# Block turns on VectorE and DMA in place of TensorE transposes

### What is the reference?

```python
h = tok(x, ...)                                  # [1, 2048, 64]
# attention, on the normed rows
q, k, v = qkv(layernorm(h))                      # 8 heads of 8
attn = softmax(q * scale @ k.T + bias[rel_idx])
h = h + (attn @ v) @ proj_w + proj_b
# slices, on the normed rows
x_mid, fx_mid = x @ W_x + b_x, x @ W_fx + b_fx   # 8 heads of 64
w = softmax((x_mid @ W_slice + b_slice) / temp)  # slice weights, 8 x 64 per token
token = (w.T @ fx_mid) / (w.sum(tokens) + 1e-5)
out_slice = softmax(q(token) @ k(token).T * SCALE) @ v(token)
h = h + (w @ out_slice) @ W_out + b_out
```

### What was edited?

The values bank is turned by VectorE in 32x32 blocks as it is read, divided in that form, and turned back in blocks into the rows that the projection takes (`proj_w` is packed in the matching order). The weight tiles of three spans are turned in 32x32 blocks by VectorE into `w_blocks`; 16 DMA transfers per span put the blocks in their places in `wT`. The tokens of a span thereby stand in another order in `wT`, which the last copies on ScalarE follow; the last span's weights are still turned by TensorE. The steps at which a post's pieces stand are moved.

```diff
-        POST_AT = [seg_ends[1], seg_ends[1] + 26, seg_ends[1] + 52]
-        TURN_OUT, ATT_AT, PROJ_AT, NORM_AT, X2_AT = 2, 4, 5, 6, 9
-        LOGITS_AT, MAX_AT, EXP_AT = (10, 12, 14, 16), (11, 13, 15, 17), (12, 14, 16, 18)
-        SUM_AT, TURN_AT = (13, 15, 17, 19), (18, 19, 20, 21)
-        SUMS_AT = (22, 24)
+        POST_AT = [seg_ends[1], seg_ends[1] + 26, seg_ends[1] + 50]
+        ATT_AT, PROJ_AT, NORM_AT, X2_AT = 2, 3, 4, 7
+        LOGITS_AT, MAX_AT, EXP_AT = (8, 10, 12, 14), (9, 11, 13, 15), (10, 12, 14, 16)
+        SUM_AT, BLOCK_AT = (11, 13, 15, 17), (13, 15, 17, 19)
+        SUMS_AT = (16, 20)
...
+            for j in range(SPANS - 1):
+                at = ENDED[j] * SPAN
+                sp.wait_ge(S["w_block"], 4 * (j + 1))
+                for i in range(4):
+                    for x in range(4):
+                        sp.dma_start(wT[32 * x:32 * x + 32, :, at + i * P:at + (i + 1) * P],
+                                     w_blocks[32 * i:32 * i + 32, x::4, :, :].rearrange("q a s p -> q a (s p)")
+                                     ).then_inc(S["wT_in"], 16)
...
-            def turn(j):
-
-                pe.wait_ge(S["osb_ok"], j + 2)
...
             def projection(j, b):
                 pe.wait_ge(S["aT_ok"], j + 1)
...
                 s = k % 4
                 if s == 0:
-                    pe.wait_ge(S["wT_ok"], k + 4)
+                    pe.wait_ge(S["slog_read"], k + 4)
+                pe.wait_ge(S["w_ok"], k + 2)
...
-                    if at == TURN_OUT:
-                        turn(j)
-                    if at == ATT_AT:
-                        att_turned(j, UNDER)
...
-                        if at == TURN_AT[s]:
-                            weights_turned(k, UNDER, k if s >= 1 else 0)
...
-                        pe.wait_ge(S["wT_ok"], 4 * c)
+                        pe.wait_ge(S["wT_in"], 16 * 16 * c)
...
-                    v.tensor_copy(osb[:, :], bank(PV_BANK)).then_inc(S["osb_ok"], 1)
+                    v.transpose(flat, bank(PV_BANK)).then_inc(S["osb_ok"], 1)
...
             def normalise(j):
...
+                o = rows_out[:, :, :].rearrange("p m (g r) -> p m g r", g=2)
+                link(v.reciprocal(rec[:, :, :], o[:, :, :, DH]))
+                v.tensor_tensor(att[:, :, :].rearrange("p m (g r) -> p m g r", g=2)[:, :, :, 0:DH], o[:, :, :, 0:DH],
+                                rec[:, :, :].unsqueeze(3).to_broadcast([P, SPAN // 32, 2, DH]), ALU.mult
+                                ).then_inc(S["att_norm"], 1)
+                dve.wait_ge(S["att_norm"], j + 1)
+                if j >= 1:
+                    dve.wait_ge(S["proj_mm"], j)
+                v.transpose(attT, att[:, :, :].rearrange("p m r -> p (m r)")).then_inc(S["aT_ok"], 1)
...
-            def weights_turned(k, b):
-                dve.wait_ge(S["w_T"], k + 1)
-                at = (4 * ENDED[k // 4] + k % 4) * P
-                v.tensor_copy(wT[:, :, at:at + P], bank(b).rearrange("p (a t) -> p a t", a=4)
-                              ).then_inc(S["wT_ok"], 1)
+            def weights_blocked(k):
+
+                j, s = k // 4, k % 4
+                dve.wait_ge(S["w_ok"], k + 1)
+                if j >= 1 and s == 0:
+                    dve.wait_ge(S["wT_in"], 16 * 16 * j)
+                v.transpose(w_blocks[:, :, s, :], wn[:, s, :]).then_inc(S["w_block"], 1)
...
-                cp(yT[:, pr, :], bank(3 + pr)).then_inc(S["y_ok"], 1)
+                cp(yT[:, pr, :].rearrange("q (s i p) -> q i s p", s=4, i=4),
+                   bank(3 + pr).rearrange("q (i s p) -> q i s p", i=4, s=4)).then_inc(S["y_ok"], 1)
```

More of the change, by code:

```diff
@@ L172, in tower @@
         xa = sb("xa", [P, TILES, V])
-        att = sb("att", [P, 4, P])
+        att = sb("att", [P, SPAN // 32, 32])
         turned = sb("turned", [P, T])
@@ L201, in tower @@
         osb = sb("osb", [P, SPAN])
+        rows_out = sb("rows_out", [P, SPAN // 32, 32])
+        w_blocks = sb("w_blocks", [P, 4 * 4, 4, 32])
         part_sum = sb("part_sum", [P, SPAN])
-        rec = sb("rec", [P, 4, HG, 2])
+        rec = sb("rec", [P, SPAN // 32, 2])
         Pg = prob[:, :, :, :].rearrange("p a b t -> p (a b t)")
@@ L243, in tower @@
         slow_step tail_step sq_ok sq_mm shift_val row_fixed fx_in qk2_mm qk2_ok gf_mm gf_ok fold2_mm fold2_ok
-        proj_read scores exp_done corner_done pv_done osb_ok att_T att_norm
-        a_T aT_ok proj_mm xa2_ok x2_T x2T_ok slog_mm slog_read sexp w_ok w_T wT_ok z_mm z_read
+        proj_read scores exp_done corner_done pv_done osb_ok rows_ok att_norm
+        a_T aT_ok proj_mm xa2_ok x2_T x2T_ok slog_mm slog_read sexp w_ok w_T w_block wT_in wT_ok z_mm z_read
         w_last z_rows z_T wx_ok fx_ok qv_mm qv_ok  sexp_sum zT_ok u_mm u_ok vof_mm vof_ok s_mm s_max s_exp s_T sT_ok m_mm m_ok
@@ L309, in post @@
             for j, start in enumerate(POST_AT):
-                if start < n <= start + 26:
+                if start < n <= start + 24:
                     return j, n - start
@@ L423, in _ @@
             nc.gpsimd.memset(xa[:, :, V - 1:V], 1.0).then_inc(S["zero_ok"], 1)
-            nc.gpsimd.memset(att[:, :, V + 1:P], 0.0).then_inc(S["zero_ok"], 1)
-            nc.gpsimd.memset(att[:, :, V:V + 1], 1.0).then_inc(S["zero_ok"], 1)
+            nc.gpsimd.memset(att[:, :, :], 0.0).then_inc(S["zero_ok"], 1)
+            pool.wait_ge(S["zero_ok"], 2)
+            nc.gpsimd.memset(att[:, :, DH:DH + 1], 1.0).then_inc(S["zero_ok"], 1)
             nc.gpsimd.memset(vals[:, :, :, VW:VM], 0.0).then_inc(S["ones_ok"], 1)
@@ L716, in values @@
                 t.then_inc(S["pv_done"], 1)
-            def turn(j):
-                pe.wait_ge(S["osb_ok"], j + 2)
[L721 to L727, removed]
             def att_turned(j, b):
                 pe.wait_ge(S["att_norm"], j + 1)
+                flat = att[:, :, :].rearrange("p m r -> p (m r)")
                 for s in range(4):
-                    t = tr(bank(b)[:, s * P:(s + 1) * P], att[:, s, :], ident)
+                    t = tr(bank(b)[:, s * P:(s + 1) * P], flat[:, s * P:(s + 1) * P], ident)
                 t.then_inc(S["a_T"], 1)
@@ L736, in projection @@
                 pe.wait_ge(S["aT_ok"], j + 1)
+                if j == 0:
+                    pe.wait_ge(S["v_ok"], SPANS)
+                elif j < SPANS - 1:
+                    pe.wait_ge(S["z_read"], j)
                 for s in range(4):
@@ L757, in weights_turned @@
                     pe.wait_ge(S["w_ok"], k + 1)
-                pe.wait_ge(S["slog_read"], 4 * (k // 4) + 4)
                 if last_read:
@@ L856, in tail @@
                 mm(bank(5)[0:DF, 0:DF], W["w_qT"], W["w_kT"], start=True, stop=True).then_inc(S["qk2_mm"], 1)
-                att_turned(c, 2)
                 projection(c, 3)
@@ L924, in tail @@
                 t.then_inc(S["s_mm"], 1)
-                weights_turned(4 * c + 2, 7, 4 * c + 1)
+                weights_turned(4 * c + 2, 7, 1)
                 keep_clock(4, 4)
@@ L930, in tail @@
                 t.then_inc(S["s_T"], 1)
-                weights_turned(4 * c + 3, 5, 4 * c + 2)
+                weights_turned(4 * c + 3, 5, 2)
                 pe.wait_ge(S["sT_ok"], 1)
@@ L942, in tail @@
                     if pr == 0:
-                        pe.wait_ge(S["wT_ok"], 4 * c)
+                        pe.wait_ge(S["wT_in"], 16 * 16 * c)
                     else:
-                        pe.wait_ge(S["wT_ok"], TILES)
+                        pe.wait_ge(S["wT_ok"], 4)
                     for a in range(4):
@@ L977, in _ @@
                     under(n)
-                turn(SPANS - 1)
                 tail()
@@ L993, in _ @@
                             slice_logits(4 * j + s, UNDER, 4 * j + s if s >= 1 else 0)
-                        for s in range(4):
-                            weights_turned(4 * j + s, UNDER, 4 * j + s if s >= 1 else 0)
                         for s in range(0, 4, 2):
                             slice_sums(4 * j + s)
+                att_turned(SPANS - 1, 2)
                 tail()
@@ L1254, in read_out @@
                 dve.wait_ge(S["pv_done"], seg_ends[j + 1])
-                if j >= 1:
-                    dve.wait_ge(S["att_T"], j)
+                flat = rows_out[:, :, :].rearrange("p m r -> p (m r)")
                 if ENDED[j] == SEGMENTS[0][0]:
@@ L1259, in read_out @@
                     v.tensor_tensor(osb[:, :], part_sum[:, :], bank(PV_BANK), ALU.add).then_inc(S["osb_ok"], 1)
+                    dve.wait_ge(S["osb_ok"], j + 2)
+                    v.transpose(flat, osb[:, :]).then_inc(S["rows_ok"], 1)
                 else:
-                    v.tensor_copy(osb[:, :], bank(PV_BANK)).then_inc(S["osb_ok"], 1)
+                    v.transpose(flat, bank(PV_BANK)).then_inc(S["osb_ok"], 1)
             def normalise(j):
[L1264 to L1272, removed]
+                if j == 0:
+                    dve.wait_ge(S["zero_ok"], 3)
+                dve.wait_ge(S["osb_ok"], j + 2)
+                if ENDED[j] == SEGMENTS[0][0]:
```

(25 more changed lines are left out.)

### What did one profiled run look like?

The page is one execution under the profiler, slowest core; times in us unless marked ns, Lnnn a source line. Parts: engine busy times, 40 slices in busy tenths (PEclk is TensorE's granted clock), DMA queues, the critical chain, the costliest instruction groups (busy, mean ns, idle before and its releaser), DMA issues.

```text
span 374.1 us, 6253 instructions
## 1 busy us (share of the span) xinstructions
PE 343.1 (92%) x2374; PEld 138.8 (37%) x2374; DVE 158.3 (42%) x539; ACT 286.3 (77%) x354; POOL 26.6 (7%) x35
## 2 busy tenths in 40 slices
PE   5878888799999999999998999999999999978994
PEld 5657777433332221212222213223222223136861
DVE  4646658963456430002445302445214254047541
ACT  1124566787789999999999899999899999924221
POOL 2630000000000000000012100022000031000200
PEclk9999999999999999999999999999999999999898
DMA  8900000011001121000000000000000000000002
GB/s 229 225 3 0 0 2 2 0 44 42 2 2 53 69 60 68 7 2 0 2 3 0 2 0 2 0 2 1 3 0 2 0 2 0 3 1 2 0 2 61
DMA packets 5355, 8.36 MB, mean 22 GB/s; under 512 B 2506, under 2 KB 3786, under 8 KB 5290
## 3 DMA queue, kind: packets, MB, share of 16 engines
q1 hardware_dynamic: 5322, 7.92, 7.7%
HBM read 6.21 MB, written 1.70 MB: 21 GB/s over the span
## 4 chain that ended last, share of the span: by engine, by line
PE 66%; DVE 13%; ACT 10%; issue 8%; DMA 1%; POOL 0%; ACTq 0%; DVEq 0%
PE ps L713 24%; PE ps L695 15%; ACT prob L1636 9%; PE ps L451 3%; PE ps L751 2%; PE ps L762 2%; PE ps L537 2%; PE ps L949 2%; PE ps L771 2%; DVE prob L1112 1%; PE ps L615 1%; PE ps L738 1%; PE ps L498 1%; DMA pack_early<-in_early 1%; PE ps L493 1%
## 5 line engine op out<-in xcount | busy, mean ns | idle before, releaser
L1636 ACT ACTIVATE prob<-ps 128x1024 f32<-128x1024 f32 x256 | 240.1, 1100 | 13.5 <-PE ps L695 13.2
L713 PE MATMUL ps<-prob,vals 128*25 128x512 f32 x1024 | 135.4, 601 | 1.2 <-ACT prob L1636 0.5
L695 PE MATMUL ps<-Qs,Ks 64*128 64x512 bf16 x512 | 93.1, 383 | 4.4 <-ACT Qs L1614 0.8
L695 PEld LDWEIGHTS ps<-Qs,Ks 64*128 64x128 bf16 x512 | 23.1, 93 | 93.8 <-issue 44.7
L435 POOL TENSOR_TENSOR wn<-wn,s 128x512 f32<-128x512 f32 x15 | 15.6, 1043 | 312.0 <-DVE s L1321 312.0
L713 PEld LDWEIGHTS ps<-prob,vals 128*25 128x25 f32 x1024 | 18.8, 102 | 45.4 <-issue 35.0
L451 PE MATMUL ps<-pack_early 128*128 128x128 f32 x144 | 23.6, 310 | 4.6 <-DMA pack_early<-in_early 4.4
L451 PEld LDWEIGHTS ps<-pack_early 128*128 128x128 f32 x144 | 21.2, 219 | 6.4 <-DMA pack_early<-in_early 4.4
L1261 DVE COPY osb<-ps 128x512 f32<-128x512 f32 x3 | 2.1, 692 | 43.3 <-PE ps L713 43.3
L1320 DVE TENSOR_REDUCE s<-wn 128x8 f32<-128x512 f32 x16 | 10.8, 678 | 19.0 <-ACT wn L1625 18.9
L751 PE MATMUL ps<-wc,turned 64*128 64x512 f32 x32 | 15.3, 630 | 0.1
(11 more groups left out here) (242 smaller groups left out, 337.3 us busy)
## 6 DMA issues: line engine op xcount, KB each, us to landing
parts_dram<-parts SPq DMA_DIRECT2D x9, 128.0 KB
pack_msg<-in_msg SPq DMA_DIRECT2D x1, 682.0 KB, 6.9
pack_ffn<-in_ffn SPq DMA_DIRECT2D x1, 644.0 KB, 8.6
Qs<-parts_dram SPq DMA_DIRECT2D x6, 96.0 KB
pack_corner<-in_corner SPq DMA_DIRECT2D x1, 516.0 KB, 11.3
turned<-in_ids SPq DMA_DIRECT2D x2, 256.0 KB, 4.9
out<-prob SPq DMA_DIRECT2D x2, 256.0 KB, 3.5
pack_early<-in_early SPq DMA_DIRECT2D x1, 393.5 KB, 3.6
```

The lines of the kernel that those rows point to most:

```text
L695: t = mm(bank(2 * score_buf(s) + i), Ks[rows, J // 4, pair, J % 4 * P:(J % 4 + 1) * P], Qs[rows, c, pair, :], start=True, stop=True)
L713: t = mm(ps[32 * j:32 * j + VM, PV_BANK, :], vals[:, J, j, VW * g:VW * g + VM], prob[:, s, j % 2, :], start=(n in seg_starts), stop=(n + 1 ...
L1636: a(prob[:, s % PROBS, :, :], ps[:, b:b + 2, :], ACT.Exp).then_inc(S["exp_done"], 1)
```

### What were the times without the change?

| | |
|---|---|
| time, three runs | 375.29, 376.1, 376.4 us |
| the profiled execution's own time, its span | 375.95 us, 374.1 us |
| PE (TensorE matmuls) busy | 343.1 us, 92% |
| ACT (ScalarE) busy | 286.3 us, 77% |
| DVE (VectorE) busy | 158.3 us, 42% |
| POOL (GpSimd) busy | 26.6 us, 7% |
| chain that ended last | PE 66%, DVE 13%, ACT 10%, issue 8%, DMA 1% |

### Faster or slower?

The edit saved 1.5% of the run time.

The changed kernel took 370.89 us (median of four runs: 370.67, 371.36, 371.12 and 366.37) against 376.15 us before in the same set of runs: a ratio of 0.9846, with a 95% interval of 0.9812 to 0.9881. Three of the four runs had a mean granted TensorE clock of 0.985, the fourth, at 366.37 us, 0.998. The profiled execution took 370.67 us, its span is 368.9 us. Busy times barely moved: PE 338.1 us (343.1 before), ACT 285.2 (286.3), DVE 158.2 (158.3).

What follows compares the result with a forecast made beforehand. The loop was taken as bound by two nearly full engines, ScalarE in plain steps and TensorE in steps with transposes. 376.1 - 3.5 (loop) - 1.4 (tail) = 371.2 us, between 369.0 and 374.2.

Steps and rivals of the forecast that it cites:

- the loop's term: Loop: weight and attention-row turns off TensorE and sums spread win back 3.5 us of ScalarE's idle time.
- The failed step: Loop: ScalarE's idle time in three 20 us windows, 3.9 us, taken as the loss, most of it to come back.
- The handovers in the tail: After the loop: values read to projection on VectorE alone, 0.1 us per handover, 2.5 us instead of 3.9.
- The term of 1.4 us: After the loop: VectorE alone from values read to projection, without TensorE's two turns, saves 1.4 us.
- The rival: VectorE block turn costs three copies; tail loses 2.8 us more, TensorE waits, about 377.5 us; slower had chance 0.07.
- The 48 transfers: Weight blocks put in place: at least 30 us until the output reads them, so they should cost nothing.

Runs made afterwards that it cites:

- the weights' part alone: Kernel before with VectorE block turns of the weights, transfers and sums at steps 18 and 22, attention rows still turned by TensorE: 372.67 us, ratio 0.9927.
- the two spread arrangements: Changed kernel with weights turned by TensorE again every second step: turns between the logits, 378.81 us; logits first in four steps running, 377.37 us.

### Why the prediction's sum came out, though the loop's term was too small and the clock was left out

The kernel was forecast at 371.2 us, 4.9 less than before, and took 370.89. That the sum came out is luck: the loop gave 2.6 us more than its term, and the tail took 1.1 us more where 1.4 less was forecast, because the clock fell in it. The one run whose mean clock leaves no room for that fall took 366.37 us, below the stated range of 369.0 to 374.2.

**The main cause: the weight turns are out of TensorE's queue in the loop.** The prediction put the gain of the loop at 3.5 us, from twelve four-matmul turns and the slice sums that crowded TensorE into making ScalarE wait. The direction and the mechanism were right: the loop takes 247.3 us to step 126 instead of 253.4, 6.1 us less. With the turns put back on TensorE in four steps running and the sums behind them, and the attention part of the change kept, the loop took 252.9 us and the kernel 375.13 us, the time before (375.12). With the weights' part alone, on the kernel before, the loop took 250.1 us, with one new wait of 1.6 us in it.

The lengths of the steps part the gain in the last of the three spans that the loop finishes, where TensorE waits for neither VectorE nor GpSimd: of 1.4 us there 0.7 come from the turns, 0.4 from a group of slice sums that now lies in a step with an exponential of the slice weights on ScalarE (2.33 us instead of 1.81), where TensorE has room, and 0.3 from the attention rows. The sums could move there because they no longer wait for the turned tiles to be copied out of the PSUM bank that both used. No run moved the sums alone, so their share rests on the step lengths. The first two spans gave 2.9 and 1.7 us; there the turns and sums of the kernel before also met VectorE's reading out of a span.

**What the turns cost was not TensorE's time alone.** Put back in steps that left TensorE room, the turns cost nothing outside of waits (a step with one lasts 1.81 us, as a plain one), against 0.7 us a span in crowded steps; but they need the one free PSUM bank that the logits and sums also use, they need their weights ready, and TensorE takes its work in order. In the two spread arrangements it waited for the engines that read that bank or make the weights, and the loop was 8.4 and 11.1 us longer than the changed kernel's. So the block turns gain by leaving that bank and queue, and not as 12 x 0.59 us of matmuls saved. Whether some other spacing of TensorE turns would match them was not found out.

**The size of the loop's term.** The failed step was to read the loss from ScalarE's idle time: 1.90 + 1.30 + 0.66 = 3.9 us in three windows of 20 us. Over all of steps 50 to 126 ScalarE was idle for 5.5 us in the kernel before and 0.6 in the changed one, while these steps lasted 9.6 and 3.5 us longer than 1.81 us apiece with 0.52 for each slice exponential. So the windows left out 1.6 us of idle time, and the idle time showed little more than half of the loss there was. A likely reading: a plain exponential's record lasts 1.07 us (median), yet one starts every 0.905 us (3.62 us for four), so records overlap; one that follows a gap hides the overlap it lost, and the idle time tells too little. The 18 gaps in these steps, at 1.07 - 0.905 = 0.16 us each, would be 2.9 of the 4.1 us that the idle time misses. The distances between starts tell the whole.

**The handovers in the tail.** The term of 1.4 us for doing the attention rows on VectorE alone was right: from the read of the values bank to the projection it takes 2.37 us instead of 3.89, 1.5 less. The two turns cost 0.71 to 0.72 us each, as assumed from the copy's 0.70.

**The clock in the tail, which the prediction left out.** The tail as a whole got 1.1 us longer. In the trace, right after TensorE's wait of 1.3 us ahead of the projection, the granted clock falls from 1.00 to 0.50 (from 2.4 to 1.2 GHz) for 10.2 us. The way from the projection to the first slice maximum takes 11.35 us instead of 7.58: 3.8 us lost. The kernel before had one fall of 3.4 us, later, which cost 1.07 us (13.87 us from the last division to the output's product, 12.80 in the changed kernel). So the tail gained 1.5 and 1.1 and lost 3.8. With four matmuls put into the wait the same way took 7.60 us and the kernel 367.33 us, with no fall of that length in four runs. With the weights turned by TensorE in every second step, and the same wait unfilled, the clock stayed at full in the trace, and the same way took 7.59 us; so the longer way is the clock's doing, whatever moves the clock. The one run of the changed kernel whose mean clock was 0.998 took 366.37 us, 4.7 less than the other three, at 0.985. The Trainium skill, on the page "TensorE: Matmul & The Clock Gate", section "Part 1: The HAM clock gate", says that the slow level is the default and activity releases it, and that the point at which the clock rises varies from run to run. The fall behind the wait agrees with the first; the other fall of the kernel before, at 351 us, is not explained by it, since TensorE was busy for 1.64, 1.55 and 1.69 us of the three windows of 2 us from 344 us on.

What decides in which execution the clock falls stays open. The weights' part alone, with TensorE's turns of the attention rows back, fell as well (6.8 us at half). In the trace before, TensorE was busy for 1.28, 1.39 and 1.22 us of three windows of 2 us after the loop, and the clock stayed at full:

```profile
328.00:330.00 2.00, 1.28 (x12) 1.00 0.00 0
330.00:332.00 2.00, 1.39 (x6) 1.00 0.00 0
332.00:334.00 2.00, 1.22 (x9) 1.00 0.00 0
```

**The rival** of a block turn at three times the copy's price, with 377.5 us, did not come: the price is the copy's. The 48 transfers cost nothing, as forecast: two steps last 3.61 us while they run, as elsewhere, and ScalarE is busy for 19.9 of 20 us.

### What carries over to other kernels?

A turn that one engine makes, in the queue and through the bank that the loop needs, can cost more than its own time; here block turns on an engine with room, and transfers that nobody waits for, took that cost away. Work that must stay on TensorE costs least in steps in which the other engine is the longer one: a group of sums cost 0.4 us in a plain step and nothing in one with a slice exponential. Read what a loop loses from the distances between the starts of its bounding instructions, not from that engine's idle time. When work is taken off TensorE between two stages, look at the granted clock behind the gap that is left: here the clock took back more (3.8 us) than the shorter chain gave (1.5 us), and with four matmuls put into the gap the long fall was gone in four runs.

### What did the runs show of the hardware?

A VectorE block turn of a 128x512 f32 tile takes 701 to 716 ns from SBUF or PSUM, against 691 to 692 for the copy. With a TensorE wait of 1.3 us filled by four matmuls (1.16 us), the granted clock stayed at 1.00 through a stretch that ran at 0.50 for 10.2 us without them; with the same wait unfilled it stayed at 1.00 in the trace of a kernel with the weights turned by TensorE, so the wait alone does not decide it. Exponentials of 128x1024 f32 last 1.07 us in the records and start every 0.905 us. Among runs of the same kernel the mean granted clock differs: 0.985 three times and 0.998 once for the changed kernel, with 4.7 us between; 0.989 to 0.992 in four runs and 0.998 in two for the weights' part alone, with 1.2 to 2.0 us between.
